# Cross-attention on one core: the turns of the maxima one beat later

**Profile.** The page is one execution under the profiler, slowest core; times in us unless marked ns, Lnnn a source line. Parts: engine busy times, 40 slices in busy tenths (PEclk is TensorE's granted clock), DMA queues, the critical chain, the costliest instruction groups (busy, mean ns, idle before and its releaser), DMA issues.

```text
span 657.6 us, 12076 instructions
## 1 busy us (share of the span) xinstructions
PE 600.0 (91%) x3746; PEld 323.9 (49%) x3746; DVE 514.4 (78%) x691; ACT 422.8 (64%) x679; POOL 345.2 (52%) x425
## 2 busy tenths in 40 slices
PE   2448899999999999999999999999999999997973
PEld 2435364645555555555555554646455554542412
DVE  2726777888888888888888888888888878888744
ACT  4214667676767677676867677676767676765551
POOL 5314433475565656474664666464755556543343
PEclk9759899999999999999999999999999999997977
DMA  8983726356382726456462817365563827072011
GB/s 310 297 190 117 174 87 176 124 135 188 100 227 75 190 89 170 156 138 193 106 208 81 230 63 177 128 160 171 129 193 94 229 77 183 31 175 76 35 33 64
DMA packets 58177, 95.05 MB, mean 145 GB/s; under 512 B 13728, under 2 KB 36256, under 8 KB 58144
## 3 DMA queue, kind: packets, MB, share of 16 engines
q1 hardware_dynamic: 58144, 94.66, 50.5%
HBM read 64.23 MB, written 29.36 MB: 142 GB/s over the span
## 4 chain that ended last, share of the span: by engine, by line
PE 87%; DMA 4%; DVE 4%; SPq 2%; ACT 2%; issue 1%; POOL 0%; POOLq 0%; DVEq 0%
PE s_pair L495 26%; PE work_bank L473 23%; PE sum_bank L528 19%; PE work_bank L480 16%; PE turn_bank L540 3%; DMA q_stack<-q_scratch 2%; DVE tops L746 2%; DMA biases<-in_b_qkv 1%; ACT probs L645 1%; PE turn_bank L575 1%; DMA q_scratch<-q_parts 0%; DVE wq_l L826 0%; SPq L254 0%; SPq L255 0%; DVE resid L792 0%
## 5 line engine op out<-in xcount | busy, mean ns | idle before, releaser
L746 DVE TRANSPOSE_TENSOR_REDUCE tops<-s_pair 128x32 f32<-128x1024 f32 x256 | 318.7, 1245 | 100.6 <-PE s_pair L495 91.6
L645 ACT ACTIVATE probs<-s_pair 128x1024 f32<-128x1024 f32 x256 | 262.0, 1024 | 174.5 <-PE s_pair L495 171.8
L495 PE MATMUL s_pair<-q_stack,k_stack 50*128 50x512 f32 (+1 forms) x1024 | 194.3, 453 | 26.0 <-DVE tops L746 12.3
L495 PEld LDWEIGHTS s_pair<-q_stack,k_stack 50*128 50x128 f32 (+1 forms) x1024 | 78.5, 187 | 134.7 <-DVE tops L746 85.2
L528 PE MATMUL sum_bank<-probs,v_ones 128*32 128x512 f32 x1024 | 140.0, 619 | 1.1 <-ACT probs L645 1.1
L401 POOL TENSOR_TENSOR attn_l<-attn,attn_h 128x256 fp32r<-128x256 f32 x64 | 47.1, 736 | 76.7 <-ACT attn_h L675 76.7
L473 PE MATMUL work_bank<-xT_h,wq_h 128*128 128x256 f32 x256 | 78.4, 306 | 4.7 <-DVE wq_l L826 4.7
L444 POOL TENSOR_TENSOR resid<-resid,bo_row 128x1024 f32<-128x1024 f32 x16 | 38.0, 2375 | 65.7 <-DMA resid<-in_x 65.7
L473 PE MATMUL work_bank<-xT_l,wq_h 128*128 128x256 f32 x256 | 72.0, 281 | 0.0
L473 PE MATMUL work_bank<-xT_h,wq_l 128*128 128x256 f32 x256 | 71.9, 281 | 0.0
L473 PEld LDWEIGHTS work_bank<-xT_h,wq_h 128*128 128x128 f32 x256 | 49.0, 191 | 27.7 <-issue 27.4
(11 more groups left out here) (75 smaller groups left out, 774.1 us busy)
## 6 DMA issues: line engine op xcount, KB each, us to landing
q_scratch<-q_parts SPq DMA_DIRECT2D x32, 512.0 KB, 3.9
q_stack<-q_scratch SPq DMA_DIRECT2D x64, 256.0 KB, 4.9
c_full<-in_ctx_cols SPq DMA_DIRECT2D x16, 512.0 KB, 5.3
x_full<-in_x_cols SPq DMA_DIRECT2D x16, 512.0 KB, 5.9
q_stack<-q_scratch SPq DMA_DIRECT2D x64, 128.0 KB, 5.7
resid<-in_x SPq DMA_DIRECT2D x16, 512.0 KB, 4.7
out_y<-normed SPq DMA_DIRECT2D x15, 512.0 KB, 5.8
k_scratch<-k_parts SPq DMA_DIRECT2D x16, 256.0 KB, 2.1
```

Of the source, the lines that this page charges most:

```text
L495: last = nc.tensor.matmul(dst[:, h, :], k_stack[par][r, grp, st * P:(st + 1) * P], q_stack[par][r, GROUPS * grp + 2 * pair:GROUPS * grp + ...
L645: nc.scalar.activation(probs[:, 2 * (i % 4):2 * (i % 4) + 2, :], s2_pair[:, :, :], ACT.Exp).then_inc(exp_done, 1)
L746: nc.vector.tensor_reduce(tops[:, grp, st, :].rearrange("p (k n) -> p k n", k=2)[:, :, 16 * pair:16 * (pair + 1)], s1_pair[:, :, :].rearra ...
```

**Timings so far.**

| | before |
|---|---|
| median of runs | 663.87 us |
| profiled execution: its own time | 659.39 us |
| profiled execution: span | 657.6 us |
| TensorE busy | 600.0 us (91%) |
| VectorE busy | 514.4 us (78%) |
| ScalarE busy | 422.8 us (64%) |
| GpSimd busy | 345.2 us (52%) |
| mean granted TensorE clock | 0.957 |
| chain that ended last: TensorE's share | 87% |

**Reference program.**

```python
# B = 16 batches, L = S = 256, H = 512, 32 query heads over 8 key heads of width 16, all float32
q = x @ Wq + bq;  k = ctx @ Wk + bk;  v = ctx @ Wv + bv
scores = einsum('bkgld,bksd->bkgls', q, k) * 0.25 + mask
out = einsum('bkgls,bksd->bkgld', softmax(scores, axis=-1), v)
x = merge_heads(out) @ Wo + bo + x
return (x - mean(x)) * rsqrt(var(x) + 1e-6) * gamma + beta
```

**Patch.** The four turns of the maxima and the tasks that hang on them (`top`, `mhigh`, `mlow`, `max`) get a beat number one higher. `mturn` then stands in odd beats, which have no weighted sums: behind it come projections or output. v's turn goes from beat -7 to -6, ScalarE's copy of it from -6 to -5, and `add1` from 33 to 32. Within the lists, some tasks change places.

```diff
-PE_WORK = [("mturn3", 16), ("k.0", -15), ("k.1", -15), ("v.0", -14), ("v.1", -13), ("q0.0", -13), ("mturn0", 4),
-           ("q0.1", -11), ("q1.0", -11), ("q1.1", -10), ("q2.0", -9), ("q2.1", -9), ("mturn1", 8), ("vturn", -7),
-           ("q3.0", -7), ("q3.1", -7), ("y0.0", 26), ("y0.1", 27), ("y0.2", 27), ("mturn2", 12), ("y1.0", 29), ("y1.1", 29),
+PE_WORK = [("mturn3", 17), ("k.0", -15), ("k.1", -15), ("v.0", -14), ("v.1", -13), ("q0.0", -13), ("mturn0", 5),
+           ("q0.1", -11), ("q1.0", -11), ("q1.1", -10), ("q2.0", -9), ("q2.1", -9), ("mturn1", 9),
+           ("q3.0", -7), ("q3.1", -7), ("vturn", -6), ("y0.0", 26), ("y0.1", 27), ("y0.2", 27), ("mturn2", 13), ("y1.0", 29), ("y1.1", 29),
            ("y1.2", 30), ("y0.3", 31), ("y1.3", 31)]
-ACT_WORK = [("attn0", 16), ("mhigh3", 16), ("x0", -16), ("x1", -15), ("attn1", 20), ("mhigh0", 4), ("k", -12), ("v", -11), ("q0", -9), ("attn2", 24),
-            ("mhigh1", 8), ("q1", -8), ("norm0", 41), ("vturn", -6), ("q2", -6), ("q3", -5), ("attn3", 28), ("mhigh2", 12),
+ACT_WORK = [("attn0", 16), ("x0", -16), ("mhigh3", 17), ("x1", -15), ("attn1", 20), ("k", -12), ("mhigh0", 5), ("v", -11), ("q0", -9), ("attn2", 24),
+            ("q1", -8), ("mhigh1", 9), ("norm0", 41), ("vturn", -5), ("q2", -6), ("q3", -5), ("attn3", 28), ("mhigh2", 13),
-DVE_WORK = [("top3", 16), ("add0", 32), ("turn1", 17), ("add1", 33), ("scale1", 18), ("back1", 19), ("stats0", 35), ("top0", 4),
-            ("turn2", 21), ("scale2", 22), ("back2", 23), ("stats1", 39), ("top1", 8), ("turn3", 25),
-            ("scale3", 26), ("back3", 27), ("top2", 12), ("turn0", 13), ("scale0", 14), ("back0", 15)]
+DVE_WORK = [("add0", 32), ("add1", 32), ("top3", 17), ("turn1", 17), ("scale1", 18), ("back1", 19), ("stats0", 35), ("top0", 5),
+            ("turn2", 21), ("scale2", 22), ("back2", 23), ("stats1", 39), ("top1", 9), ("turn3", 25),
+            ("scale3", 26), ("back3", 27), ("top2", 13), ("turn0", 13), ("scale0", 14), ("back0", 15)]
-SP_WORK = [("max3", 17), ("resid", 18), ("c", -30), ("x", -28), ("max0", 5), ("k_out", -10), ("mask", -7), ("max1", 9),
-           ("stack_k", -7), ("q_out0", -6), ("stack0", -5), ("max2", 13), ("q_out1", -3), ("stack1", -2), ("out", 47)]
+SP_WORK = [("resid", 18), ("max3", 18), ("c", -30), ("x", -28), ("max0", 6), ("k_out", -10), ("mask", -7), ("max1", 10),
+           ("stack_k", -7), ("q_out0", -6), ("stack0", -5), ("max2", 14), ("q_out1", -3), ("stack1", -2), ("out", 47)]
```

More of the change, by code:

```diff
@@ L48 @@
             ("norm1", 45), ("c0", -18),
             ("c1", -17)]
-DVE_WORK = [("top3", 16), ("add0", 32), ("turn1", 17), ("add1", 33), ("scale1", 18), ("back1", 19), ("stats0", 35), ("top0", 4),
-            ("turn2", 21), ("scale2", 22), ("back2", 23), ("stats1", 39), ("top1", 8), ("turn3", 25),
-            ("scale3", 26), ("back3", 27), ("top2", 12), ("turn0", 13), ("scale0", 14), ("back0", 15)]
-POOL_WORK = [("c1", -16), ("attn0", 16), ("mlow3", 16), ("x0", -15), ("x1", -14), ("bias", 19), ("attn1", 20), ("mlow0", 4),
-             ("k", -12), ("factors", 40), ("attn2", 24), ("mlow1", 8), ("q0", -8), ("q1", -7), ("gamma0", 42), ("q2", -5),
-             ("attn3", 28), ("mlow2", 12), ("q3", -4), ("gamma1", 45), ("c0", -17)]
@@ new lines @@
+POOL_WORK = [("c1", -16), ("attn0", 16), ("mlow3", 17), ("x0", -15), ("x1", -14), ("bias", 19), ("attn1", 20),
+             ("k", -12), ("mlow0", 5), ("factors", 40), ("attn2", 24), ("mlow1", 9), ("q0", -8), ("q1", -7), ("gamma0", 42), ("q2", -5),
+             ("attn3", 28), ("mlow2", 13), ("q3", -4), ("gamma1", 45), ("c0", -17)]
+SP_WORK = [("resid", 18), ("max3", 18), ("c", -30), ("x", -28), ("max0", 6), ("k_out", -10), ("mask", -7), ("max1", 10),
+           ("stack_k", -7), ("q_out0", -6), ("stack0", -5), ("max2", 14), ("q_out1", -3), ("stack1", -2), ("out", 47)]
```

**Estimate beforehand.** TensorE, never idle, was taken to bound the long beats, and VectorE's maximum to cap the short ones. A loss of 0.46 us a batch, about 7 us over 16, diluted to about 5, gave 669 us, range 658 to 677.

**Effect.** The edit cost 1.6% of the run time.

The kernel after the change takes 674.31 us (median of four runs, 671.64 to 677.78), the kernel before 664.1 us in the same series: a ratio of 1.0157, with a 95% interval of 1.0114 to 1.0199. The change makes the kernel slower by 1.6%. The forecast was 669 us, range 658 to 677.

What follows compares the result with a forecast made beforehand.

Steps and rivals of the forecast that it cites:

- a short beat without its turn is held at 0.55 + 1.25 + 0.05 = 1.85 us: Short beats: VectorE's maximum caps the return, 1.85 us against 2.04, so two of four return some 0.15 us each.
- the two short beats behind the layer norm's statistics return nothing: Two of a batch's four short beats: VectorE starts its maximum late after the statistics, so they return nothing.
- a long beat pays about 0.19 us: Long beats, before projections or output: each moved turn costs about 0.19 us, as v's turn does; four a batch.
- v's turn only exchanges one long beat for another: Long beats: v's turn leaves one for another, costing nothing.
- The sum, 0.46 us a batch: Whole batch: 4 x 0.19 - 2 x 0.15 = 0.46 us lost, over 16 batches about 7 us.
- the maxima come a beat later but in time: Maxima reaching q_stack behind k's and q's bulk transfers: seemingly 1 to 2 us of room; a stall would add.
- the ends of the execution: Start and end, where TensorE waits for other things: they dilute the loss of about 7 us to about 5.
- The other side, 654 us: Short beats: VectorE catches up, all 64 turns return 0.15 us, 664 - 9.6 = 654; faster by over 0.3% had chance 0.25.

Runs made afterwards that it cites:

- two local repairs: Changed kernel with the statistics moved into short beats 4 and 8: 674.38 us; changed kernel with VectorE's order at the batch's end put back: 675.11 us.

**Why the prediction was right, and where its sum was off.**

The measured outcome is 674.31 us against 664.1, a loss of 1.6%, and its main cause is that the time TensorE saves in its short beats (the four of a batch's 16 that held a turn of the maxima, and hold no projections) is not its own to save. A turn of the maxima costs 0.16 to 0.17 us in a long beat and 0.34 in a short one, so on TensorE alone the move would pay. But the short beat can't end before VectorE has taken the maximum over the scores, which starts 0.55 us behind them or later and lasts 1.25. With VectorE's maximum halved in the short beats alone, these beats, which took between 1.85 and 2.06 us, fell to 1.67, and the changed kernel took 646.59 us where the unchanged one with the same relief took 656.09. Of the 0.51 us that a batch lost, the turns' place on TensorE makes 0.29 and the rest of the change 0.22: with only TensorE's four turns put back a batch took 36.82 us, against 37.11 and, in the unchanged kernel, 36.60.

Point by point:

- That a short beat without its turn is held at 0.55 + 1.25 + 0.05 = 1.85 us by VectorE (start of the maximum, its length, the step to the next scores): right. The two without a late start went from 2.00 to 1.85.
- That the two short beats behind the layer norm's statistics return nothing: right, 2.03 before and 2.06 and 2.03 after. With the statistics moved out of the way both fell to 1.85 too.
- That a long beat pays about 0.19 us, priced by v's turn: too much. The row of the turn itself shows 0.16 to 0.17, and against the kernel with TensorE's four turns put back the long beats took 0.14, 0.14, 0.14 and 0.17 more.
- That v's turn only exchanges one long beat for another: right. With TensorE's four turns put back and v's left in its new place, beat 9 lost 0.18 and beat 10 gained 0.17.
- The sum, 0.46 us a batch, against 0.51 measured: near, but by luck, as two errors nearly cancel. The four turns were priced at 0.76 us and cost 0.59, which makes the turns' part 0.29 and not 0.46, and the reordering of VectorE, 0.22, was left out. The change puts both additions of the residual into one short beat and the small reduction ahead of the turn of the sums. So the weighted sums of beat 2 wait for VectorE, and this beat went from 2.56 to 2.81 us. With TensorE's turns back in their old places this beat still took 2.80 us and the kernel 666.73, a ratio to before of 1.0051.
- That the maxima come a beat later but in time: right. TensorE waited once for their DMA in the whole execution, 0.3 us.
- That the ends of the execution, where TensorE waits for other things, dilute the loss to about 5 us: this is the step that failed, and it is why 669 us came out too low. Fourteen batches in the middle already lost 9.8 us in the profiled execution, 6.3 in thirteen of them and 3.5 in one, and the start and the end gave nothing back. In that one the residual's load, issued ahead of the last maxima, lands early; GpSimd's addition of the bias then runs right behind another of its operations, and a multiplication on VectorE that meets them takes 3.78 us instead of 0.42. With the load put back behind the maxima, that batch took 36.99 us instead of 40.12, and the kernel 671.57; how much of the medians' 2.7 us is this batch isn't sure.
- The other side, 654 us with all turns returning 0.15 us, needed a VectorE that isn't the cap. That isn't what the kernel does, but its arithmetic was sound: with VectorE's maximum halved in the short beats the move took 0.67 us off a batch, 0.17 a turn, and 9.5 us off the kernel.

That multiplication reads two operands from SBUF. The Trainium skill, "SBUF — State Buffer", section "Who interferes with whom", says that such a VectorE instruction contends with a GpSimd instruction that reads SBUF. By the same page's section "SBUF: two separate sides", whichever of the two starts first gets the shared ports for its whole instruction. The traces agree that the multiplication stood still behind GpSimd: it began at 119.66 while GpSimd's pair of subtractions (118.29 to 120.80) ran and ended at 123.44, 0.28 us behind GpSimd's next operation (to 123.16). But that operation began at 120.77, when the multiplication was already waiting, and still went ahead of it, so here VectorE lost to more than the one instruction that came first.

What isn't settled: the profiled span grew by 15.1 us, more than the 10.2 us between the medians, and the profiled execution of the unchanged kernel was itself 4.7 us faster than its median. Of the 15.1 us the fourteen batches between the second and the last turn of v hold 9.8, the start 0.7 and the end 4.6. In the end TensorE's busy time for the same work rose from 62.0 to 67.6 us, at a mean granted clock of 0.78 instead of 0.85. Whether the change makes that isn't shown: the changed kernel with VectorE's maximum halved, which was faster, had 0.78 in its end too, the unchanged kernel with the maximum halved 0.92, and over the runs of the unchanged kernel the mean granted clock lay between 0.942 and 0.963.

**What to carry to other kernels.**

A TensorE that shows no idle time may still have a second engine ending with it, beat for beat. Before moving work out of a stretch, lay that engine's chain beside it and take the longer of the two as the new length. Moving work from a short stretch to a long one pays only where the short one is truly TensorE's. In a schedule in which VectorE is nearly full over several beats, count the reordering of its small tasks and its meetings with GpSimd as costs of their own: two local repairs here each won their beat and lost it again two to three beats on.

**What the runs showed of the hardware.**

- The same two transposes on TensorE take 0.34 us from start to start of the next operation between scores and weighted sums, and 0.16 to 0.17 between scores and projections. The Trainium skill, "TensorEngine Tiling (Array Packing)", section "Key Properties", says that changing the tiling mode drains TensorE. The turn uses 128 rows and 64 columns, the sums 32 columns and the projections 128, so in either place the shape changes behind the turn, and the drain alone doesn't give the difference of 0.17 us; no run here isolates it.
- One VectorE multiplication of 128 x 256 floats took 0.42 us alone, 1.43 to 1.51 where it met one GpSimd operation of 1.25, 2.20 with two (0.73 and 1.27) and 3.78 with two longer ones (1.25 and 2.39), the second of which followed without a gap.
- After a stretch of 5 us in which TensorE was busy 3.10, with a wait of 1.90 us for VectorE, its granted clock fell to 0.67 over the next 5 us and was 1.00 again after that.
